# Tree-position attention in front of local attention: parts of positions on VectorE, early products on ScalarE, first loads and first packing in another order

## The edit

- The first input is loaded by the first DMA of SyncE; the identity and the weights `w_vr` are loaded by ScalarE's queue.
- For batches 0, 1 and 2 ScalarE makes the products `kk` from `pn` (three activations at the place "positions"); VectorE only rounds them.
- "parts" runs on VectorE for all batches, two steps later than before for batches 3 to 7 and at (5, 2) for batch 2.
- "node sums" lies one part later; `with_queries` goes ahead of `maximum` at one more pair of eight.
- The first packing goes in three pieces: pair 0, then pairs 1 to 3, then pairs 4 to 7, each piece issued when the one before has landed.

```diff
-WHEN = {... "node sums": (-18, 1), ... "parts": (-17, 1), ...}
+WHEN = {... "node sums": (-18, 2), ... "parts": (-15, 1), ...}
-ZEROTH = {"parts": (-15, 1), ...}
-THIRD = {... "parts": (4, 0), ...}
+THIRD = {... "parts": (5, 2), ...}
+EARLY_TURNS = 3
...
     def sync(sp):
-        for dst, src in ((w_vr[:], io["w_vr"]), (ident[:], io["ident"])):
-            sp.dma_start(dst, src).then_inc(S["first_in"], 16)
...
-                for half in TWO:
+                if b == 0:
+                    pack(sp, 0, 0, 0, slice(0, 1))
+                    for counted, pairs in ((1, slice(1, GROUP_A)), (2, slice(GROUP_A, PAIRS))):
+                        sp.wait_ge(S["packed0"], 16 * 4 * counted)
+                        for t in TWO:
+                            pack(sp, 0, counted - 1, t, pairs)
+                for half in TWO if b else ():
                     for t in TWO:
-                        if b or not t:
-                            pack(sp, b, half, t)
+                        pack(sp, b, half, t)
...
-            if c == 0 and p % GROUP_A == 0:
+            if c == 0 and (p % GROUP_A == 0 or g == 1):
                 k = 2 * (b % 2) + p // GROUP_A
-                pe.wait_ge(S[f"packed{k}"], 16 * 4 * (b // 2 + 1))
+                pe.wait_ge(S[f"packed{k}"], 16 * 4 * (b // 2 + 1 + (k == 0 and g > 0)))
...
-                    dve.wait_ge(S["pn_sb"], b + 1)
-                    if b == 0:
-                        dve.wait_ge(S["front_in"], FRONT)
-                    link(dve.tensor_scalar(kk[:, f, :], pn[:], float(fqs[f] / (2 * np.pi)), cols[:, 0:1], ALU.mult, ALU.add))
+                    if b < EARLY_TURNS:
+                        dve.wait_ge(S["kk_sb"], 3 * b + f + 1)
+                    else:
+                        dve.wait_ge(S["pn_sb"], b + 1)
+                        link(dve.tensor_scalar(kk[:, f, :], pn[:], float(fqs[f] / (2 * np.pi)), cols[:, 0:1], ALU.mult, ALU.add))
                     link(dve.tensor_scalar(kk[:, f, :], kk[:, f, :], ROUND, ROUND, ALU.add, ALU.subtract))
...
             b = batch_at("parts", r, part)
-            if b in (0, 1):
+            if b is not None:
...
-                    dve.wait_ge(S["U_sb"], FREQS)
+                    dve.wait_ge(S["U_sb"], FREQS * b)
...
-            bank_idle = r % PAIRS in (0, 3, 4)
+            bank_idle = r % PAIRS in (0, 3, 4, 7)
...
     def scalar(act):
+            b = batch_at("positions", r, part)
+            if b is not None and b < EARLY_TURNS:
+                act.wait_ge(S["pn_sb"], b + 1)
+                if b == 0:
+                    act.wait_ge(S["front_in"], FRONT)
+                else:
+                    act.wait_ge(S["z_sb"], 3 * b)
+                for f in range(3):
+                    act.activation(kk[:, f, :], pn[:], ACT.Identity, bias=cols[:, 0:1], scale=float(fqs[f] / (2 * np.pi))).then_inc(S["kk_sb"], 1)
+
+        for dst, src in ((ident[:], io["ident"]), (w_vr[:], io["w_vr"])):
+            act.dma_start(dst, src).then_inc(S["first_in"], 16)
...
             if batch_at("pack", r, part) == 0:
                 act.wait_ge(S["split_kept"], 16 * 6)
                 act.wait_ge(S["keys_set"], 2)
-                for half in TWO:
-                    pack(act, 0, half, 1)
+                pack(act, 0, 0, 1, slice(0, 1))
...
     def gpsimd(pool):
-            b = batch_at("parts", r, part)
-            if b is not None and b >= 2:
-                pool.wait_ge(S["pn_sb"], b + 1)
-                pool.tensor_tensor(pos[:], pos[:], pn[:], ALU.subtract).then_inc(S["parts_sb"], 1)
-                pool.wait_ge(S["parts_sb"], 3 * b + 1)
-                pool.tensor_tensor(pos[:], pT[:], pos[:], ALU.mult).then_inc(S["parts_sb"], 1)
-                pool.wait_ge(S["parts_sb"], 3 * b + 2)
-                pool.wait_ge(S["U_sb"], FREQS * b)
-                pool.tensor_tensor(phere[:], pT[:], pos[:], ALU.subtract).then_inc(S["parts_sb"], 1)
```

More of the change, by code:

```diff
@@ L156 @@
 MAX_DONE = (2, 3, 4)
-WHEN = {"load x": (-20, 0), "turn x": (-19, 0), "values 0": (-19, 1), "values 1": (-19, 2), "node max": (-18, 0), "node sums": (-18, 1),
-        "turn probs": (-17, 0), "keep probs": (-17, 1), "positions": (-17, 0), "turns 0": (-17, 1), "parts": (-17, 1), "angle 0": (-16, 0),
+WHEN = {"load x": (-20, 0), "turn x": (-19, 0), "values 0": (-19, 1), "values 1": (-19, 2), "node max": (-18, 0), "node sums": (-18, 2),
+        "turn probs": (-17, 0), "keep probs": (-17, 1), "positions": (-17, 0), "turns 0": (-17, 1), "parts": (-15, 1), "angle 0": (-16, 0),
         "turns 1": (-16, 1), "angle 1": (-16, 2), "turns 2": (-15, 0), "angle 2": (-15, 1), "sines": (-15, 2), "weighted cosines": (-12, 0),
@@ L162 @@
         "node totals": (14, 1), "node values": (14, 2), "project": (15, 1), "variance": (15, 2), "normalise": (16, 0), "store": (16, 1)}
-ZEROTH = {"parts": (-15, 1), "q 0": (-6, 0), "q 1": (-6, 0), "k 0": (-6, 0), "k 1": (-6, 0), "high q": (-6, 1), "high k": (-6, 1), "mid q": (-6, 2),
+ZEROTH = {"q 0": (-6, 0), "q 1": (-6, 0), "k 0": (-6, 0), "k 1": (-6, 0), "high q": (-6, 1), "high k": (-6, 1), "mid q": (-6, 2),
           "mid k": (-6, 2), "keep split": (-5, 0), "pack": (-5, 0)}
@@ L169 @@
          "keep probs": (3, 2), "positions": (3, 2), "turns 0": (4, 0), "angle 0": (4, 1), "turns 1": (4, 2), "angle 1": (5, 0),
-         "turns 2": (5, 1), "angle 2": (5, 2), "parts": (4, 0), "sines": (5, 2), "weighted cosines": (6, 0)}
+         "turns 2": (5, 1), "angle 2": (5, 2), "parts": (5, 2), "sines": (5, 2), "weighted cosines": (6, 0)}
 WEIGHTED_SECOND = {(-1, 2): (3,), (0, 0): (0,), (0, 1): (1,), (0, 2): (2,)}
+EARLY_TURNS = 3
 FOLD_AT, CONSTANTS_AT = (-16, 0), (-19, 0)
@@ L230, in soft_rope_stage @@
     S = Sems(nc, ctx, """first_in front_in late_in zeroed keys_set run_set folded fold_ps x_in0 x_in1 xT_ps xT_sb vr_ps lg_sb v1_sb lg_shifted ex_sb prob_sb
-        probe_sb pT_ps pT_sb pT_kept pn_sb parts_sb z_sb G_sb U_sb V_sb cs_ps cs_sb rope_ps cw_sb qk_ps turned qk_sb high_sb rem_sb mid_sb
+        probe_sb pT_ps pT_sb pT_kept pn_sb kk_sb parts_sb z_sb G_sb U_sb V_sb cs_ps cs_sb rope_ps cw_sb qk_ps turned qk_sb high_sb rem_sb mid_sb
         split_sb split_kept packed0 packed1 packed2 packed3 s_ps max_sb mS_sb mT_ps mT_sb max_in0 max_in1 max_in2 max_in3
@@ L278, in passed, with pack @@
             eng.wait_ge(S[sem], min(n, most))
-    def pack(eng, b, half, t):
-        pairs, into = slice(GROUP_A * half, GROUP_A * half + GROUP_A), (q6, k6)[t]
+    def pack(eng, b, half, t, pairs=None):
+        pairs, into = pairs or slice(GROUP_A * half, GROUP_A * half + GROUP_A), (q6, k6)[t]
         for e in TWO:
@@ L337, in sync @@
                     if b >= 1:
-                        sp.wait_ge(S[f"packed{2 * ((b - 1) % 2) + half}"], 16 * 4 * ((b - 1) // 2 + 1))
+                        k = 2 * ((b - 1) % 2) + half
+                        sp.wait_ge(S[f"packed{k}"], 16 * 4 * ((b - 1) // 2 + 1 + (k == 0)))
                 for t, n in ((0, 0), (1, 0), (0, 1), (0, 2), (1, 1), (1, 2)) if b == 0 else ((0, 0), (0, 1), (0, 2), (1, 0), (1, 1), (1, 2)):
```

## What the kernel has to compute

```python
node_probs = softmax(logits)                        # 4 nodes per head
expected_pos = cumsum(node_probs, axis=2) - node_probs
pos = clip(expected_pos, 0.0, 1023); pf = pos.astype(int32); frac = pos - pf
cos = cos_c[pf] + frac * (cos_c[pf + 1] - cos_c[pf])   # the same for sin
cos_w = einsum('bhsk,bhskd->bhsd', node_probs, cos)
q_r = q * cos_w + rotate_half(q) * sin_w            # k_r likewise
scores = q_r @ k_r^T * SCALE + log(node_probs @ node_probs^T + 1e-8)
out = softmax(causal(scores)) @ v
x = layernorm(x + out @ Wo)
...                                                 # two layers of local attention with gated MLP, a last layernorm
```

## Where the time went without the edit

| | |
|---|---|
| time, median of 3 runs | 1271.48 us (1270.31 to 1272.28) |
| the profiled execution | 1271.69 us, span of its trace 1269.9 us |
| TensorE busy | 1161.6 us (91%) |
| VectorE busy | 913.7 us (72%) |
| ScalarE busy | 678.3 us (53%) |
| GpSimd busy | 553.4 us (44%) |

### Its profile

One profiled execution on the slowest core, in us unless ns is written; L12 is line 12 of the kernel. 1 busy time (PEld: TensorE's weight loads), 2 busy tenths in 40 slices (PEclk: granted clock), 3 DMA queues, 4 the chain that ended last, 5 costly groups with the idle time before them and its releaser, 6 DMA issues. The chain is left out here.

```text
span 1269.9 us, 33188 instructions
## 1 busy us (share of the span) xinstructions
PE 1161.6 (91%) x13643; PEld 600.8 (47%) x13643; DVE 913.7 (72%) x1503; ACT 678.3 (53%) x1076; POOL 553.4 (44%) x637
## 2 busy tenths in 40 slices
PE   5467999999999998998999999999999999999987
PEld 3223333333333333335556555655565556555554
DVE  7999797979786666756677667767766686677535
ACT  4325757666665554644455445544554565555443
POOL 2055446363635310456544554454446435544400
PEclk8677999999999999999899999999999999999999
DMA  2532436262524343005101220122022112202210
GB/s 64 122 98 40 100 61 131 41 138 47 118 58 92 92 122 94 18 1 133 49 26 32 56 55 18 40 56 56 13 52 64 40 34 56 56 12 54 56 27 17
DMA packets 60913, 77.51 MB, mean 61 GB/s; under 512 B 9010, under 2 KB 46684, under 8 KB 59740
## 3 DMA queue, kind: packets, MB, share of 16 engines
q1 hardware_dynamic: 59932, 74.61, 24.6%
q10 hardware_dynamic: 832, 0.79, 0.4%
HBM read 40.28 MB, written 19.92 MB: 47 GB/s over the span
## 5 line engine op out<-in xcount | busy, mean ns | idle before, releaser
L1899 POOL TENSOR_TENSOR b_W<-b_W,b_rot 128x512 f32<-128x512 f32 x128 | 160.6, 1274 | 261.4 <-DVE b_rot L1798 261.4
L603 DVE TENSOR_REDUCE a_mN<-ps 128x2 f32<-128x256 f32 (+3 forms) x256 | 202.5, 817 | 52.6 <-PE ps L399 52.2
L761 ACT ACTIVATE a_E<-ps 128x768 f32<-128x768 f32 (+1 forms) x192 | 168.8, 879 | 133.2 <-PE ps L425 130.4
L439 PE MATMUL ps<-a_E,a_v 128*36 128x512 f32 (+3 forms) x1024 | 178.0, 447 | 15.6 <-DVE a_Ot L623 8.7
L1260 PE MATMUL ps<-b_w_qkv,b_hT 128*128 128x512 f32 x384 | 184.7, 612 | 1.1 <-DVE b_v L1735 0.8
L1797 DVE TENSOR_TENSOR b_W<-ps,b_tab 128x512 f32<-128x512 f32 x128 | 87.9, 687 | 111.4 <-ACT b_sq L1556 111.2
L1546 ACT ACTIVATE b_E<-ps 128x512 f32<-128x512 f32 x128 | 69.4, 594 | 153.7 <-PE ps L1227 153.6
L1853 POOL TENSOR_TENSOR b_W<-b_W,b_rn 128x512 f32<-128x512 f32 x128 | 129.9, 1042 | 1.9
L393 PE MATMUL ps<-a_k,a_q 48*64 48x128 bf16 (+3 forms) x1024 | 78.9, 308 | 25.4 <-DMA a_k<-split_rows 15.9
L1260 PEld LDWEIGHTS ps<-b_w_qkv,b_hT 128*128 128x128 f32 x384 | 66.8, 189 | 73.2 <-issue 72.7
L439 PEld LDWEIGHTS ps<-a_E,a_v 128*36 128x36 f32 x1024 | 45.6, 112 | 113.5 <-issue 63.8
(11 more groups left out here) (250 smaller groups left out, 2354.7 us busy)
## 6 DMA issues: line engine op xcount, KB each, us to landing
a_Pq<-kept_probs SPq DMA_DIRECT2D x128, 72.0 KB
b_v_even<-b_v SPq DMA_DIRECT2D x16, 520.0 KB, 5.2
b_v_even<-b_v SPq DMA_DIRECT2D x16, 390.0 KB, 6.4
split_rows<-a_s SPq DMA_DIRECT2D x16, 384.0 KB, 2.8
a_q<-split_rows SPq DMA_DIRECT2D x32, 192.0 KB, 4.6
a_k<-split_rows SPq DMA_DIRECT2D x28, 192.0 KB, 5.4
split_rows<-a_s SPq DMA_DIRECT2D x16, 256.0 KB, 2.1
b_xT<-xs SPq DMA_DIRECT2D x16, 256.0 KB, 3.0
```

Source lines behind the costliest of these rows:

```text
L439: last = pe.matmul(ps[64 * e:64 * e + NODES * AUG, PV, P * j:SEQ], v2[:, j, at:at + NODES * AUG], E[g % 2][:, e, E_OFF[j]:E_OFF[j] + E_COL ...
L603: dve.tensor_reduce(mN[G_ % 2][:, i, 2 * pp:2 * pp + 2], ps[:, first:first + 2, off:off + P * i + P], AX_X, ALU.max).then_inc(S["max_sb"], 1)
L761: act.activation(E[g % 2][:, :, CHUNK_OFF[c]:CHUNK_OFF[c] + n], ps[:, S0:S0 + 2, 0:n], ACT.Exp, scale=SCALE_A).then_inc(S["E_sb"], 1)
L1899: pool.tensor_tensor(w, w, r, ALU.add).then_inc(S["add_sb"], 1)
```

## On the chip

The kernel now needs 1.9% more time.

The changed kernel took 1296.74 us (median of 4 runs, 1294.55 to 1298.51) beside 1271.81 us for the kernel before: a ratio of 1.0194, with a 95% interval of 1.0182 to 1.0207. It is 25 us slower, where 1267.2 us had been forecast. The profiled execution has a span of 1292.7 us.

A forecast was written before the change was run, and what follows sets the result against it. It took three stretches to have different limits, with TensorE setting the pace from 130 us on. Gains of 1 + 2.3 + 1 = 4.3 us, and zero from 130 us on, gave 1271.5 - 4.3 = 1267.2 us, range 1261.5 to 1273.5 us.

The forecast's parts named there:

- From 130 us on ... I count zero: From 130 us, TensorE setting the pace: about 1 us waiting per batch, offset by operations no longer beside GpSimd's parts; net zero.
- The half microsecond of idle time: VectorE's idle time in the parts behind the 2.1 us burst; TensorE should therefore wait perhaps 1 us per batch.
- The clock: At pair 4: less TensorE idle time should hold its clock up, a gain of about 1 us.
- The strongest way to a slower time: 2.1 us burst delays maxima and turned queries fully, five times: 10.4 us against 4.3 gained, 1277.6 us; slower by over 0.2%: 0.15.
- The forecast of 1 us before the pairs: Before the pairs: 0.7 us from three operations leaving VectorE, with a remainder of the first load about 1 us.
- The first load: Before the pairs: first input issued about 0.9 us earlier, most of it given back as TensorE waits for weight copies.
- At pair 4: TensorE's 4.79 us wait for VectorE's maxima: 1.34 us leaves VectorE, 0.9 us from a faster operation, plus about 1 us clock.
- forecast of 4.3 us for the whole beginning: Sum of all gains: 1 us before the pairs, 2.3 us at pair 4 and 1 us from the clock.

## Looking back

### Why the prediction was wrong

**The outcome and its cause.** The kernel became 25 us slower (1296.7 us, ratio 1.0194, where 1267.2 us had been forecast) because two groups of VectorE's operations, the node sums and the parts, were put where TensorE, which sets the pace once the pairs follow each other, has to wait for what they hold up, and because TensorE's granted clock fell behind about half of these waits. Four kernels, all with the other edits, separate the two groups:

| node sums | parts of batches 2 to 7 | time, us |
|---|---|---|
| old place | GpSimd, old place | 1271.2 |
| one part later | GpSimd, old place | 1282.6 |
| old place | VectorE, new place | 1283.1 |
| one part later | VectorE, new place | 1296.7 |

The later node sums alone cost 11.4 us, the parts alone 12.0 us, and together they cost 25.6 us. That is 2.2 us more than their sum, which is of the size of the scatter (the changed kernel's four runs lie between 1294.6 and 1298.5 us).

**The step that failed: "From 130 us on ... I count zero".** For the stretch in which eight pairs of a batch follow each other, it balanced 1 us of waiting per batch for the parts against as much won from GpSimd's silence, and it had no term for the later node sums. What the runs showed in place of zero is 11.4 us for the one and 12.0 us for the other.

- *The node sums one part later* had no term. They are three small operations, and moving them by one part looked free. But TensorE turns their result at the start of the part that follows. Before, the result was ready 3.4 us ahead of that; after, TensorE waits 1.86 us for it in each of four batches, and for batch 3, whose probabilities are turned at 110 us, 3.05 us instead of 0.78 us. VectorE had 2.7 us of idle time just before and could not use it, as its order is fixed. Putting this one entry of a table back took 13.6 us off the changed kernel.
- *The parts on VectorE* were priced rightly at 2.1 us and placed wrongly in the sum. The half microsecond of idle time that was to absorb them lies behind them; what is due first is the product with the queries, one maximum later. It had been done 0.2 us ahead of TensorE, and now TensorE waits 2.06 us for it, nearly the whole burst, where 1 us had been forecast. With the node sums in the old place and the parts on VectorE two steps later than in the changed kernel, the kernel took 1272.3 us instead of 1283.1 us. The amount of work was therefore not the trouble: on the same engine it cost 1.1 us over the kernel with the parts on GpSimd (1271.2 us).
- *What was won back* was small. VectorE's product and rounding of a full turn fell from 0.85 and 1.37 us to 0.48 and 0.43 us once GpSimd no longer ran beside them, but TensorE, which sets the pace, had not been waiting for them. TensorE's wait of 1.0 us per batch for GpSimd's values disappeared too, but so it did in the kernel with the parts back on GpSimd, so it comes from one of the other edits.
- *The clock*, which the forecast had only as a gain at the start, worked against it. After one wait of 1.86 us the granted clock was 0.72 of 2.4 GHz for the next 6.1 us, where it had been 1.00, and two matmuls took 2.07 instead of 1.12 us. Two batches of the kernel with the node sums back, with the same waits and the same busy time of the other engines, took 59.4 us at a clock of 1.00 and 61.0 us at 0.97. Over the four batches that became longer, by 21.7 us in all, TensorE's idle time rose by 13.2 us and its busy time, for the same matmuls, by 8.5 us: nearly two fifths of the loss is the clock. The Trainium skill, "TensorE: Matmul & The Clock Gate", section "HAM oscillation — how this bites in real kernels", describes a loop whose repeated wait throttles the array anew in every round; the trace agrees in that each of the four batches ran at 0.95 to 0.97, but the clock did not fall after every wait.

The strongest way to a slower time had been named as the burst being paid in full, five times, 10.4 us. That mechanism is what the parts did, and 12.0 us, with the clock's share in it, is its size. It was held unlikely, and alone it makes less than half of the loss.

**The beginning.** The forecast of 1 us before the pairs, from three products that leave VectorE, was about right: VectorE's first maximum started at 55.80 instead of 56.98 us, 1.2 us earlier. The first load brought 0.1 us, as the weights from the other queue came last. At pair 4 the forecast was 3.3 us in all, 2.3 us for two faster operations and 1 us for the clock, and TensorE's wait of 4.79 us for VectorE's maxima was named as what would shrink. That wait did not change, as it ends before the operations that were sped up; the next one fell from 2.92 to 0.69 us. So the size of this term was right at another wait than the one named, which is luck in part. The clock's term was not measured alone; from 54 to 90 us it rose from 0.74 to 0.78, and from 90 to 130 us from 0.76 to 0.80. With the node sums in their old place and the parts on VectorE, the spread of batch 2's cosines on TensorE started at 124.42 us, 4.0 us earlier than before, near the forecast of 4.3 us for the whole beginning; in the changed kernel, with the later node sums, it was 2.6 us.

**What stays open.** With both harmful edits taken back the kernel reached 1271.2 us, a ratio of 0.9989, though 2.8 us had been gained by 126 us. A batch was 0.2 us longer there (58.1 us), and 1.5 us were left at the last node totals. In each batch TensorE's wait of 1.0 us for GpSimd's values was gone, and waits of 0.7 us for the split maxima and of 0.3 us for the maxima had come in its place. That fits the edit that puts the product with the queries ahead of a maximum at one more pair, but no kernel with this edit alone taken back was run. Behind the last totals the profiled execution of that kernel (1273.5 us, the slowest of its ten) lost 3.3 us against the kernel before, which no run explains. Why the clock fell after some of the waits and not after others is open as well.

### What to carry to other kernels

Before an operation is moved to a later place in an engine's fixed order, look up who reads its result and how long it has lain ready: 3.4 us of lead turned into a wait of 1.9 us with a move by one part. Work that is added to an engine with slack must lie ahead of the slack, with nothing between the two that the pacing engine waits for: the next result on that engine that the pacing engine reads, and how long it has lain ready, says what the addition costs. The same three operations in each batch cost 12.0 us in all at one place of VectorE's order and 1.1 us at another. And a small move that repeats in every batch is multiplied by the batches, while a gain in the preparation of the first ones comes once: 4 us against 25.

### What was not expected of the hardware

- A single wait of about 2 us, between long stretches of matmuls, can be followed by the lower clock. In the changed kernel, behind five of the nine waits of 1.86 to 2.06 us between 130 and 400 us, those at 169.88, 196.94, 234.41, 322.81 and 385.75 us, the granted clock was 0.72 over the next 6 us; behind the four others, at 133.97, 261.46, 297.33 and 360.26 us, it stayed at 1.00. In the kernel before, whose longest wait from 128 to 600 us is 1.5 us, it was 1.00 throughout, and so it was in the kernel with the parts at the later place on VectorE, which waits 1.3 us in each of five batches.
- VectorE's product of two tiles, 128x512 in f32, takes 0.69 us with GpSimd idle. With the parts at the later place two operations of this kind took 1.53 and 1.65 us beside GpSimd's own, and each ended about 0.55 us after the operation of GpSimd that was running when it started; the later of these two operations of GpSimd took 1.72 us, where the same one takes 1.26 us in the kernel before. The Trainium skill, "SBUF — State Buffer", section "Who interferes with whom", states that the two engines share one pair of ports under an exclusive lock, and that an instruction of VectorE with two inputs in SBUF contends with one of GpSimd that reads SBUF. The trace agrees: the delayed operations end one behind the other.
